# Pair tensor as one maximum, with the subtracted W2 a_j term added in PSUM

## The edit

relu(a_i - a_j + b1) equals max(a_i + b1, a_j) - a_j. VectorE now takes the maximum in one pass (`most`), with hu = a + b1 and hv = a both written by ScalarE from PSUM, and the relu pass over the pair tensor on ScalarE is gone. The term -W2 a_j is the same for every i: TensorE computes W2 a_j for the 80 tokens after layer 1 of the convolutions (two matmuls), ScalarE writes its negative, rounded to float32r, into the upper part of `key_w`, VectorE writes the rounding rest into the lower part, and for each chunk one float32r matmul of `key_w` with a one-hot matrix adds it to the same PSUM tile ahead of the two W2 matmuls.

```diff
         rstd = sb("rstd", [S, 2])
 
         xnT = sb("xnT", [128, KD, S])
-        hT = sb("hT", [128, S])
+        hu = sb("hu", [128, S])
+        hv = sb("hv", [128, S])
+        key_w = sb("key_w", [64 + HALF, 2 * PG], F32R)
+        key_hot = sb("key_hot", [64 + HALF, HALF], F32R)
         pair = sb("pair", [128, NCH, CH, S])
         r2 = sb("r2", [128, NCH, CW])
         sim_rows = sb("sim_rows", [128, CW])
...
                         pool.wait_ge(idx_done, a)
                     pool.tensor_tensor(sim[:, :], sim_in[:, :], off_diag[:, :], ALU.mult).then_inc(sim_done, 1)
                 if prs:
-                    pool.wait_ge(diff_done, NCH * (b - 1) + 1)
+                    pool.wait_ge(most_done, NCH * (b - 1) + 1)
                     pool.tensor_tensor(hx[:, 1 - e, :], h[:, :], xa[:, :], ALU.add).then_inc(hx_done, 1)
                 if tok:
                     for k in range(2):
...
                 def chunk(c):
                     if not prs:
                         return
-                    pe.wait_ge(pair_done, NCH * p + c + 1)
+                    if c == 0:
+                        pe.wait_ge(key_done, p + 1)
+                    pe.wait_ge(most_done, NCH * p + c + 1)
                     at_least(pe, r2_done, NCH * p + c - 1)
+                    pe.matmul(Z[c % 2][:, 0:CW], key_w[:, :],
+                              key_hot[:, :].unsqueeze(1).to_broadcast([64 + HALF, CH, HALF]),
+                              start=True, stop=False)
                     for m in range(2):
                         mm = pe.matmul(Z[c % 2][PG * m:PG * m + PG, 0:CW], w2[:, :],
                                        pair[:, c, :, HALF * m:HALF * m + HALF],
-                                       start=True, stop=True)
+                                       start=False, stop=True)
                     mm.then_inc(z_done, 1)
 
                 def third(s):
...
                                        start=(k == 0), stop=(k == KD - 1))
                     mm.then_inc(qkv_psum, 1)
                 conv_layer(1)
+                if prs:
+                    pe.wait_ge(hT_done, 2 * p + 2)
+                    for m in range(2):
+                        mm = pe.matmul(X[0:HALF, PG * m:PG * m + PG], hv[:, HALF * m:HALF * m + HALF], w2[:, :],
+                                       start=True, stop=True)
+                    mm.then_inc(key_psum, 1)
                 chunk(0)
                 chunk(1)
                 chunk(2)
...
                         if l + 1 < L:
                             act.activation(xc[0:CC, e, l + 1, 0:D - 2], xs[CC:, 3:1 + D], ACT.Copy).then_inc(xc_top, 1)
 
-                def pair_relu(lo, hi):
-                    if prs:
-                        act.wait_ge(diff_done, NCH * p + hi)
-                        act.activation(pair[:, lo:hi, :, :], pair[:, lo:hi, :, :], ACT.Relu,
-                                       bias=b1).then_inc(pair_done, hi - lo)
-
                 def relu(c):
                     if prs:
                         act.wait_ge(z_done, NCH * p + c + 1)
...
                 gate(0)
                 if prs:
                     act.wait_ge(hT_psum, p + 1)
-                    act.activation(hT[:, :], X[:, KD * S:KD * S + S], ACT.Copy).then_inc(hT_done, 1)
+                    at_least(act, most_done, NCH * p)
+                    act.activation(hv[:, :], X[:, KD * S:KD * S + S], ACT.Copy).then_inc(hT_done, 1)
+                    act.activation(hu[:, :], X[:, KD * S:KD * S + S], ACT.Identity, bias=b1).then_inc(hT_done, 1)
                 if tok:
                     absolute(n, o + 1)
                     condition(n, o, [L - 1])
                 top_copy(0)
-                pair_relu(0, 1)
-                pair_relu(1, 2)
+                if prs:
+                    act.wait_ge(key_psum, p + 1)
+                    at_least(act, z_done, NCH * p)
+                    act.activation(key_w[0:HALF, :], X[0:HALF, 0:2 * PG], ACT.Identity, scale=-1.0).then_inc(key_hi, 1)
                 gate(1)
                 relu(0)
-                pair_relu(2, 3)
                 relu(1)
-                pair_relu(3, 4)
                 top_copy(1)
                 relu(2)
                 relu(3)
-                pair_relu(4, 6)
                 gate(2)
                 top_copy(2)
                 relu(4)
-                pair_relu(6, 8)
                 if att:
                     act.wait_ge(exp_in, a + 1)
                     act.activation(prob[:, :, :], score[:, :, :], ACT.Exp, scale=HD ** -0.5).then_inc(exp_done, 1)
...
             dve.memset(enc[CC:CC + 1, :, :], 1.0)
             dve.memset(aoT[KQ:KQ + 1, :], 1.0).then_inc(h1_free, 16)
             dve.memset(minus_half[:, :], -0.5)
+            dve.memset(key_w[:, :].bitcast(F32), 0.0)
+            dve.memset(key_hot[:, :].bitcast(F32), 0.0)
             dve.memset(ident[:, :], 0.0).then_inc(zeros_set, 1)
+            dve.wait_ge(consts, 2)
+            for k in range(2):
+                ins = dve.tensor_copy(key_hot[64 * k:64 * k + HALF, :], ident[0:HALF, 0:HALF])
+            ins.then_inc(hot_done, 1)
             dve.wait_ge(tok_w_in, 16 * 5)
             dve.wait_ge(const_chain, 2)
             dve.tensor_scalar(gate_b[:, :], gate_bias, 0.5, None, ALU.mult).then_inc(bn_ready, 1)
...
                     dve.scalar_tensor_tensor(xs[CC:, 1:1 + D], gated[CC:, :], 0.5, xs[CC:, 1:1 + D],
                                              ALU.mult, ALU.add).then_inc(x_bot, 1)
 
-                def diff(lo, hi):
+                def most(lo, hi):
 
                     if not prs:
                         return
...
                         at_least(dve, z_done, NCH * p)
                     shape = [128, CH * (hi - lo), S]
                     dve.tensor_tensor(pair[:, lo:hi, :, :].rearrange("p c i j -> p (c i) j"),
-                                      hT[:, CH * lo:CH * hi].unsqueeze(2).to_broadcast(shape),
-                                      hT[:, :].unsqueeze(1).to_broadcast(shape),
-                                      ALU.subtract).then_inc(diff_done, hi - lo)
+                                      hu[:, CH * lo:CH * hi].unsqueeze(2).to_broadcast(shape),
+                                      hv[:, :].unsqueeze(1).to_broadcast(shape),
+                                      ALU.max).then_inc(most_done, hi - lo)
 
                 def stats_of(k, src):
                     dve.bn_stats(stats[:, k, :], src).then_inc(ln_chain, 1)
...
 
                 conv_out(0)
                 if prs:
-                    dve.wait_ge(hT_done, p + 1)
-                diff(0, 1)
-                diff(1, 2)
-                diff(2, 3)
+                    dve.wait_ge(hT_done, 2 * p + 2)
+                most(0, 1)
+                most(1, 2)
+                if prs:
+                    dve.wait_ge(key_hi, p + 1)
+                    dve.scalar_tensor_tensor(key_w[64:64 + HALF, :], X[0:HALF, 0:2 * PG], -1.0,
+                                             key_w[0:HALF, :].bitcast(F32), ALU.mult, ALU.subtract).then_inc(key_done, 1)
+                most(2, 3)
                 if att:
                     dve.wait_ge(sim_done, a + 1)
                     dve.memset(turn[:, :], 0.0)
...
                     dve.wait_ge(top_done, a + 1)
                     dve.memset(turn[:, :], 0.0)
                     dve.max_index(idx[:, :], top[:, :], sim[:, :]).then_inc(idx_done, 1)
-                diff(3, 4)
+                most(3, 4)
                 if prs:
                     dve.wait_ge(qkv_psum, p + 1)
                     dve.tensor_tensor(qkv[:, (e + 1) % 2, :], G[0:S, 1, 0:3 * KQ], bqkv[:, :],
                                       ALU.add).then_inc(qkv_done, 1)
                 conv_out(1)
-                diff(4, 6)
+                most(4, 6)
                 if tok:
                     recip(n, o + 1, 0)
                 if att:
                     dve.wait_ge(idx_back, 16 * a + 16)
                     dve.tensor_scalar(pick[:, :, :], idx_all[:, :, :].rearrange("j i r -> j r i"), key_no[:, 0:1],
                                       None, ALU.is_equal).then_inc(pick_done, 1)
-                diff(6, 8)
+                most(6, 8)
                 conv_out(2)
                 if tok:
                     recip(n, o + 1, 1)
```

More of the change, by code:

```diff
@@ L149, in tokens_and_attention @@
         zeros_set = sem("zeros_set")
+        hot_done = sem("hot_done")
         const_chain = sem("const_chain")
@@ L159, in tokens_and_attention @@
         xnT_psum, xnT_done, hT_psum, hT_done = sem("xnT_psum"), sem("xnT_done"), sem("hT_psum"), sem("hT_done")
+        key_psum, key_hi, key_done = sem("key_psum"), sem("key_hi"), sem("key_done")
         qkv_psum, qkv_done = sem("qkv_psum"), sem("qkv_done")
-        diff_done, pair_done, z_done, r2_done, w3_done = sem("diff_done"), sem("pair_done"), sem("z_done"), sem("r2_done"), sem("w3_done")
+        most_done, z_done, r2_done, w3_done = sem("most_done"), sem("z_done"), sem("r2_done"), sem("w3_done")
```

(1 more changed line is left out.)

## The computation

```python
h = einsum('bsd,fd->bsf', xn, W1)                       # a_i, 128 features per token
pair = relu(h[:, :, None, :] - h[:, None, :, :] + b1)   # relu(a_i - a_j + b1)
pair = relu(einsum('bijf,gf->bijg', pair, W2) + b2)
sim = einsum('bijg,og->bijo', pair, W3)[..., 0] + b3[0]
sim = sim.at[:, diag, diag].set(0.0)
_, top_idx = top_k(sim, max(1, int(S * 0.1)))           # 8 keys per token
```

## Baseline

| what | value |
|---|---|
| time, median of 3 runs (lowest to highest) | 3666.41 us (3655.08 to 3670.32) |
| span of the profiled execution | 3651.6 us |
| TensorE matmul busy | 3219.3 us (88%) |
| VectorE busy | 2368.6 us (65%) |
| ScalarE busy | 1940.5 us (53%) |
| L591, `diff` on VectorE | 546.8 us in 384 instructions, idle before them 4.3 us |
| L456, `pair_relu` on ScalarE | 445.7 us in 384 instructions |
| L328, W2 matmuls on TensorE | 451.5 us, idle before them 91.6 us, all released by L456 |
| L578, first operation of `conv_out` on VectorE | 177.0 us, idle before them 74.9 us |
| L1370, single-pass matmul of 512 columns in the experts' stage | 396 ns mean of one (they overlap) |

### Profiler output for the unedited kernel

How to read it: one execution, slowest core, us unless ns; L and a number is a source line. 1 busy time by engine, 2 the same in 40 slices (tenths; PEclk the granted TensorE clock), 3 DMA queues, 4 the chain that set the end, 5 groups by cost and what they waited for, 6 DMA issues and landing times. The chain is left out here.

```text
span 3651.6 us, 45741 instructions
## 1 busy us (share of the span) xinstructions
PE 3219.3 (88%) x13030; PEld 1778.7 (49%) x13031; DVE 2368.6 (65%) x4108; ACT 1940.5 (53%) x3163; POOL 480.2 (13%) x706
## 2 busy tenths in 40 slices
PE   6888888888888888888888888669999989999998
PEld 2333333333333333333333333666555568888886
DVE  4878878788888888878788788563332224334334
ACT  4777767777777777777777777111332211111111
POOL 0101101011010010110101101112222202111111
PEclk8989989999999999999999999558999999999999
DMA  4000000000000000000000000522443322212211
GB/s 127 21 17 20 22 15 22 17 20 20 17 22 19 18 20 18 20 19 17 22 16 20 20 17 21 169 70 84 135 130 111 103 81 84 90 58 74 99 58 46
DMA packets 105814, 180.55 MB, mean 49 GB/s; under 512 B 28954, under 2 KB 42603, under 8 KB 105260
## 3 DMA queue, kind: packets, MB, share of 16 engines
q1 hardware_dynamic: 92332, 135.96, 11.6%
q0 software_dynamic: 13440, 44.05, 3.8%
HBM read 112.17 MB, written 67.80 MB: 49 GB/s over the span
## 5 line engine op out<-in xcount | busy, mean ns | idle before, releaser
L299 PE MATMUL Y<-xs,conv_w 128*128 128x512 f32 x1028 | 555.7, 666 | 141.5 <-ACT xs L449 127.7
L591 DVE TENSOR_TENSOR pair<-hT 128x800 f32<-128x800 f32 (+1 forms) x384 | 546.8, 1451 | 4.3 <-ACT hT L472 0.4
L328 PE MATMUL Z<-pair,w 128*64 128x400 f32 x2048 | 451.5, 542 | 91.6 <-ACT pair L456 91.6
L456 ACT ACTIVATE pair<-pair,vectors 128x800 f32<-128x800 f32 (+1 forms) x384 | 445.7, 1176 | 2.7 <-DVE pair L591 1.1
L299 PEld LDWEIGHTS Y<-xs,conv_w 128*128 128x128 f32 x1028 | 189.3, 205 | 451.9 <-ACT xs L449 232.2
L1424 ACT ACTIVATE region<-ffn_GU 128x512 f32<-128x512 f32 x80 | 47.9, 599 | 534.3 <-PE ffn_GU L1372 485.0
L463 ACT ACTIVATE r<-Z,vectors 128x400 f32<-128x400 f32 x512 | 289.9, 591 | 54.9 <-PE Z L328 45.4
L328 PEld LDWEIGHTS Z<-pair,w 128*64 128x64 f32 x2048 | 115.7, 139 | 399.5 <-ACT pair L456 231.4
L1459 DVE TENSOR_TENSOR ffn_hid_lo<-region,ffn_hid_hi 128x512 fp32r<-128x512 f32 x80 | 55.3, 692 | 374.0 <-ACT ffn_hid_hi L1434 374.0
L267 POOL TENSOR_TENSOR rstd<-veps,minus_half 80x1 f32<-80x1 f32 x128 | 72.5, 567 | 1600.2 <-DVE veps L602 1600.2
L449 ACT ACTIVATE xs<-xs 64x512 f32<-64x512 f32 x256 | 161.0, 629 | 223.1 <-DVE xs L581 220.0
(11 more groups left out here) (193 smaller groups left out, 5449.9 us busy)
## 6 DMA issues: line engine op xcount, KB each, us to landing
y_d<-ffn_y SPq DMA_DIRECT2D x88, 256.0 KB, 2.5
sim_d<-sim_rows SPq DMA_DIRECT2D x64, 200.0 KB, 1.9
idx_all<-idx_d SPq DMA_DIRECT2D x64, 200.0 KB, 2.7
h_d<-h SPq DMA_DIRECT2D x64, 160.0 KB, 2.0
ffn_h_in<-h_d SPq DMA_DIRECT2D x40, 256.0 KB, 2.8
xn_d<-ffn_xn SPq DMA_DIRECT2D x40, 256.0 KB, 2.1
region<-xn_d SPq DMA_DIRECT2D x10, 1024.0 KB, 9.5
region<-h_d SPq DMA_DIRECT2D x10, 1024.0 KB, 11.7
```

The costliest lines, as they stand in the source:

```text
L299: pe.matmul(Y[:, 0:D], conv_w[:, l, m, :], xs[:, 2 * m:2 * m + D], start=(m == 0), stop=False)
L328: mm = pe.matmul(Z[c % 2][PG * m:PG * m + PG, 0:CW], w2[:, :], pair[:, c, :, HALF * m:HALF * m + HALF], start=True, stop=True)
L456: act.activation(pair[:, lo:hi, :, :], pair[:, lo:hi, :, :], ACT.Relu, bias=b1).then_inc(pair_done, hi - lo)
L591: dve.tensor_tensor(pair[:, lo:hi, :, :].rearrange("p c i j -> p (c i) j"), hT[:, CH * lo:CH * hi].unsqueeze(2).to_broadcast(shape), hT[:, ...
```

## A guess before measuring

The prediction took VectorE to set the pace, with the key's delay and the last one-hot matmul adding 2.0 to 2.3 us in each of 63 or 64 steps, some 130 us: 3795 us, range 3715 to 3860.

## On the chip

New time over old: 1.0192, so slower.

The changed kernel takes 3738.82 us (median of 4 runs, 3734.57 to 3742.95) beside 3668.36 us for the kernel before in the same comparison: a ratio of 1.0192, 95% interval 1.0163 to 1.022. It is slower by 70 us. The spans of the profiled executions differ by 3732.8 - 3651.6 = 81.2 us, more than the medians: the profiled execution of the kernel before was a quick one, beside times of 3655.08 to 3671.62 us.

What follows compares the result with a forecast made beforehand.

Steps and rivals of the forecast that it cites:

- VectorE sets the pace there, and the relu pass on ScalarE is off the path: From a step's first `conv_out` to the third, VectorE never idles; taking 445.7 us off ScalarE shortens nothing there.
- The key delays VectorE by about 2.0 us per step: Third maximum waits for `key_w` behind layer 1, ending about 1229.8, not 1227.85: about 2.0 us later per step.
- The one-hot matmuls cost TensorE under 0.2 us each: Eight one-hot matmuls per step on TensorE, under 0.2 us each, mostly falling in gaps.
- Sum: the end of a step adds 0.2 to 0.4 us: The last one-hot matmul stands in TensorE's busy end of the step and adds 0.2 to 0.4 us by the clock.
- The clock could give back about 2 us per step: Denser TensorE work might keep every step's end at full clock: about 2 us back, near 3660 us; faster given 0.09.

## Review

### Why the prediction was right on the direction and too high on the size

The main cause of the loss is the late key. VectorE may go on to the third maximum only when W2 a_j has been computed, and TensorE computes it behind layer 1 of the convolutions. In the changed kernel VectorE idles 171.7 us for it in all (63 waits of about 2.7 us), and the stretch between the first and the last `conv_out` of a step grows from 21.65 to 23.59 us. With these two matmuls moved ahead of layer 1, and nothing else, the stretch is 21.52 us and the kernel takes 3593.2 us, not 3738.8 us. About a third of what the late key costs was given back at the end of each step, from the last `conv_out` to the first of the next step, where TensorE's clock fell less often. In traces, 63 steps lost 63 x 1.94 = 122 us and won 63 x 0.67 = 42 us; "slow ends" below are the ends in which the granted clock falls to the 1.2 GHz level.

Step by step:

- *VectorE sets the pace there, and the relu pass on ScalarE is off the path.* Right. With that pass taken out of the kernel before, the stretch stays (21.59 us) and the kernel takes 3694.8 us, no gain over 3665.0 us. TensorE's 91.6 us of waits for the relu went to zero in the changed kernel and bought nothing.
- *The key delays VectorE by about 2.0 us per step.* Right, and by the path that was named: 1.94 us. VectorE's key operation starts 6.13 us after the first `conv_out` (1223.59 to 1229.72), and the times added up in the prediction put it at 6.07 us. VectorE's idle time is longer, 2.76 us, and its key operation adds 0.28 us; about 1.1 us come back, since GpSimd's addition of `h` and `xa`, which in the kernel before holds up the third subtraction (2.07 us long), now falls into VectorE's idle time, and the third maximum takes 0.99 us. The prediction had 0.97 us for that maximum. It read the start of the third subtraction as about 1226.5; the trace has 1225.79, which changes nothing, as the delay was taken from its end.
- *The one-hot matmuls cost TensorE under 0.2 us each.* Wrong by a factor of two. A chunk begins 1.20 us after the one before it (1230.23 to 1231.43); with the one-hot matmuls taken out, two chunks took 1.56 us, 0.78 us each: 0.42 us more per chunk. This did not decide the time: added to the kernel before they leave the stretch at 21.65 us, so TensorE has room there, and ends at full clock grew only from 11.87 to 12.10 us, the 0.2 us predicted.
- *Sum: the end of a step adds 0.2 to 0.4 us.* This is the step that failed. The mean end fell by 0.67 us, from 13.39 to 12.72 us. Ends at full clock did grow by 0.22 us; the rarer fall of the clock gave back 0.9 us, since the mean end lies 0.62 us above an end at full clock where it lay 1.52 us above one. With that term corrected the sum is 122 - 42 = 80 us, close to the 81 us between the spans. The terms of the prediction, 2.0 and 0.2 to 0.4 us, make 2.2 to 2.4 us per step, 139 to 151 us in 63 steps; its "2.0 to 2.3 us" and "some 130 us" are lower than that, and 130 us are hardly more than the key alone. Predicted were 3795 us; measured 3738.8 us.
- *The clock could give back about 2 us per step.* The mechanism was named, and the denser TensorE work was named as its cause, but it was kept out of the sum as a risk to either side: it stood in the sum at nothing. It acted, in part. The granted clock fell to the 1.2 GHz level (0.50) in the end of 32 of 61 steps before and of 17 of 61 after. All that it could have given back is the 1.52 us per step above, not about 2 us.

What kept the clock up is, in the main, the one-hot matmuls. Without them the changed kernel takes 3810.7 us, slow in 59 of 61 ends, with the same stretch from the first to the last `conv_out`. Added to the kernel before with a key of zeros they make it faster, 3598.7 us and 10 slow ends of 61, with that stretch unchanged at 21.65 us. So the change holds a loss of 122 us by its order of work and a gain of 42 us by work that fills TensorE's gaps; had the prediction counted the second it would have come out near 3746 us. The Trainium skill (TensorE: Matmul & The Clock Gate, Part 1) says that "the default state is throttled, and activity releases the throttle"; these two runs agree with it in both directions.

The one-hot matmuls are not the only thing that moves the count. With the same work on TensorE it went from 17 to 12 when the key was made early and from 32 to 39 when the relu pass was taken out. Without one-hot matmuls the kernels have 32, 39 and 59 slow ends, with them 10, 12 and 17. The slow ends also come at regular distances, mostly every third step in the changed kernel and every fifth or sixth in the kernel before with the matmuls added. So where in time the work lies seems to matter as well as how much of it there is; how the two share the effect was not tried. Which of the eight matmuls matter, and why some ends are still slow with them, was not tried.

The changed kernel with the key made early, 3593.2 us, and the kernel before with idle one-hot matmuls, 3598.7 us, are close: what the change is worth once its order is mended is about what the added TensorE work alone brings. For the relu pass taken off ScalarE and all else in the change, taken together, the 5.5 us between the two remain.

### What to carry to other kernels

When a change trades a pass on one engine for a small chain over three engines (TensorE, ScalarE, VectorE), place the head of the chain by the time its last link is needed: here two matmuls of 0.42 us in all cost 122 us behind layer 1 and nothing ahead of it, where TensorE was idle anyway. A sum of durations on the path has to include the granted clock of each stretch: count in the trace how many repeats of a stretch run at either level, and ask whether the change fills or opens gaps of TensorE ahead of it. In this kernel work added to TensorE off the path was a gain, and work removed a loss.

### What the runs showed of the hardware

Adding 512 matmuls (eight one-hot matmuls per step, whose product is zero) made the kernel before 1.7% faster (3598.7 us, ratio 0.9831), and the changed kernel without its own 512 took 3810.7 us, 72 us more. Nearly all of both lies in the end of the step, where the granted clock fell to 0.50 in 10 steps, not 32, and in 59, not 17.

A VectorE operation with two SBUF inputs that comes while a GpSimd operation on SBUF is under way is held up. In the kernel before, the third subtraction lasts 2.07 us while GpSimd's addition runs:

```profile
1225.79 2.07 DVE L591 TENSOR_TENSOR pair<-hT 128x800 f32<-128x800 f32 x1
...
1225.05 1.96 POOL L263 TENSOR_TENSOR hx<-h,xa 80x512 f32<-80x512 f32 x1 [2.13 <-DVE pair L591]
```

It ends 0.85 us after GpSimd's end (1227.01), about one undisturbed operation of 0.97 us; the second subtraction, already running when GpSimd begins, keeps its 0.98 us. In the changed kernel with the key made early, VectorE's key operation, one of whose inputs lies in PSUM, takes its usual 0.28 us in that time, the maximum behind it lasts 1.63 us and again ends 0.85 us after GpSimd's (1226.49); two maxima, the key operation and the third maximum take 3.95 us in all (1223.39 to 1227.34), beside 3.88 us for the three subtractions before. The key operation was therefore almost free. The Trainium skill (SBUF — State Buffer, section "SBUF: two separate sides") calls the port pair that VectorE and GpSimd share "an exclusive lock, not a bandwidth split" for such operations; the traces agree, by the 2.07 us of the operation that came second and the 0.98 us of the one that came first.

A float32r matmul, which is one record in the trace, costs more between float32 ones, which are two records each, than in a row of its like. The one-hot matmul of 400 columns takes 0.37 us from its start to that of the next matmul (1230.23 to 1230.60), while matmuls of one record and 512 columns in a row start 0.23 us apart in the experts' stage of the kernel before.

```profile
3200.00 0.40 PE L1372 MATMUL ffn_GU<-ffn_x_hi,ffn_w_lo 128*128 128x512 f32 x1
3200.23 0.39 PE L1370 MATMUL ffn_GU<-ffn_x_hi,ffn_w_hi 128*128 128x512 f32 x1
```

Why it costs so much more was not tried.
